# Expert products of a mixture-of-experts layer: fp32 operands against split, scaled fp16 operands

## The diff under test

The expert weights are multiplied by a scale for each expert (of `w1`) or for the whole (`w2`), computed on the chip from sums of squares, and split into an fp16 part and an fp16 remainder; y and the hidden values are split in the same way. Each fp32 product becomes three fp16 products (remainder x high, high x remainder, high x high). The gates are multiplied by the inverse scales.

- Weights are now loaded twice in pieces into a small buffer: once for ScalarE's sums of squares (`ssq0` to `ssq5`), once to be split (`split0` to `split5`: ScalarE writes the high part, VectorE the remainder). These steps are set into ORDER between the `f0` and `f1` steps.
- Per expert, ScalarE still rectifies and squares, with the square written as fp16. VectorE squares the rectified rows a second time, in fp32, and GpSimd subtracts one from the other to get the low half.
- Per element, ScalarE empties the transposed y twice (fp32 and fp16) and GpSimd forms the remainder; the first `up` waits for it.
- In `e3`, `up2` moves ahead of `down0`, and so on: two `up` stand ahead of each `down`.

```diff
 ORDER (excerpts; added lines and the changed last one)
+p0 ssq0 / ssq1 / ssq2 / ssq3 ssq4      (between gelu1 of f0 and proj_q of a1)
+p0 ssq5 / norms back                   (around max0..max2 of b0)
+p0 split0                              (after exp2 of b0)
+p0 split1 / split2 / split3            (up to int1_T of f1)
+p0 split4 / split5                     (after gelu0, after ffn1_1 of f1)
-e3 up0 up1 rank down0 gates up2 down1 up3 down2 up4 down3 up5 down4 up6 down5 up7 down6 up8 down7 down8
+e3 up0 up1 rank up2 down0 gates up3 down1 up4 down2 up5 down3 up6 down4 up7 down5 up8 down6 down7 down8

 SyncE, loads
-            for dst, src in ((moe1_sb[:], moe1_t), (moe2_sb[:], moe2_t)):
-                load(dst, src, s_moe_in)
+            for n in range(2 * GROUPS):
+                if n >= 2:
+                    sp.wait_ge(s_ssq, ssq_steps(n - 1))
+                load_moe(n)
             sp.wait_ge(s_prep_pool, 1)
             for b in range(BUFS):
                 load_values(b)
             load_context(3)
+            for n in range(2 * GROUPS):
+                if n < 2:
+                    sp.wait_ge(s_ssq, ssq_steps(2 * GROUPS - 1 + n))
+                else:
+                    sp.wait_ge(s_split_lo, split_steps(n - 1))
+                load_moe(n)

 TensorE, expert
                 if kind == "up":
                     if k == 0:
-                        pe.wait_ge(s_moe_in, 32)
+                        pe.wait_ge(s_split_hi, split_steps(2 * GROUPS))
+                        pe.wait_ge(s_split_lo, split_steps(2 * GROUPS))
                         Bb.wait_drained(pe, u, ("moe_T", 0))
+                        pe.wait_ge(s_y_lo, u + 1)
...
                     for m in range(2):
+                        rows = slice(at + m * 128, at + (m + 1) * 128)
                         for c in range(2):
-                            last = mm(up_ps[:, m * S:(m + 1) * S], moe1_sb[:, c, at + m * 128:at + (m + 1) * 128],
-                                      y_t[:, c, u % BUFS, :], start=c == 0, stop=c == 1)
+                            for left, right in ((moe1_lo, y_hi), (moe1_hi, y_lo), (moe1_hi, y_hi)):
+                                last = mm(up_ps[:, m * S:(m + 1) * S], left[:, c, rows], right[:, c, u % BUFS, :],
+                                          start=c == 0 and left is moe1_lo, stop=c == 1 and right is y_hi and left is moe1_hi,
+                                          skip_group_check=True)
                     last.then_inc(s_up, 1)
                 else:
-                    pe.wait_ge(s_sq, g + 1)
+                    pe.wait_ge(s_hidden_hi, g + 1)
...
                     for t in range(2):
                         for m in range(2):
-                            last = mm(down_ps[:, t * 256:(t + 1) * 256], relu_sb[:, g % HIDDEN_BUFFERS, m, t * 128:(t + 1) * 128],
-                                      moe2_sb[:, m, at:at + 256], start=m == 0, stop=m == 1)
+                            for right in (moe2_lo, moe2_hi):
+                                mm(down_ps[:, t * 256:(t + 1) * 256], hidden_hi[:, g % HIDDEN_BUFFERS, m, t * 128:(t + 1) * 128],
+                                   right[:, m, at:at + 256], start=t == 0 and m == 0 and right is moe2_lo, stop=False,
+                                   skip_group_check=True)
+                    pe.wait_ge(s_hidden_lo, g + 1)
+                    for t in range(2):
+                        for m in range(2):
+                            last = mm(down_ps[:, t * 256:(t + 1) * 256], hidden_lo[:, g % HIDDEN_BUFFERS, m, t * 128:(t + 1) * 128],
+                                      moe2_hi[:, m, at:at + 256], start=False, stop=m == 1, skip_group_check=True)

 ScalarE
+                elif name.startswith("ssq"):
...
+                        nc.scalar.activation(piece, piece, ACT.Square, accum_out=moe_ssq[:, at:at + 1]).then_inc(s_ssq, 1)
+                elif name.startswith("split"):
...
+                        nc.scalar.activation(part, whole, ACT.Copy, scale=moe_scale[:, e:e + 1]).then_inc(s_split_hi, 1)
 (stage b, moe)
-                    drain(Bb, it, ("moe_T", 0), y_t[:, :, it % BUFS, :],
-                          Bb.bank(it, ("moe_T", 0))[:, :].rearrange("p (m n) -> p m n", m=2))
+                    nc.scalar.activation(y_t[:], turned, ACT.Copy, scale=Y_UP)
+                    drain(Bb, it, ("moe_T", 0), y_hi[:, :, it % BUFS, :], turned, scale=Y_UP)
 (expert)
-                nc.scalar.activation(hidden, banks[BANK["e", u, ("up", k)]][:, :], ACT.Relu).then_inc(s_relu, 1)
+                if g >= SQUARE_BUFFERS:
+                    act.wait_ge(s_squared, g - SQUARE_BUFFERS + 1)
+                r = rectified[:, g % SQUARE_BUFFERS]
+                nc.scalar.activation(r, banks[BANK["e", u, ("up", k)]][:, :], ACT.Relu, scale=RELU_DOWN).then_inc(s_relu, 1)
...
-                nc.scalar.activation(hidden, hidden, ACT.Square).then_inc(s_sq, 1)
+                nc.scalar.activation(hidden_hi[:, g % HIDDEN_BUFFERS].rearrange("p m n -> p (m n)"), r, ACT.Square).then_inc(s_hidden_hi, 1)

 GpSimd
+                elif name == "moe":
+                    Bb.wait_drained(pool, it, ("moe_T", 0))
+                    g.tensor_tensor(y_lo[:, :, it % BUFS, :], y_t[:], y_hi[:, :, it % BUFS, :], ALU.subtract).then_inc(s_y_lo, 1)
+            def expert(u, kind, k):
+                if kind != "up":
+                    return
+                n = u * ROUND + k
+                pool.wait_ge(s_hidden_hi, n + 1)
+                pool.wait_ge(s_squared, n + 1)
+                g.tensor_tensor(hidden_lo[:, n % HIDDEN_BUFFERS].rearrange("p m n -> p (m n)"), squared[:, n % SQUARE_BUFFERS],
+                                hidden_hi[:, n % HIDDEN_BUFFERS].rearrange("p m n -> p (m n)"), ALU.subtract).then_inc(s_hidden_lo, 1)

 VectorE
+                elif name.startswith("split"):
...
+                        v.scalar_tensor_tensor(lo[:, :, where], piece, moe_scale[:, e:e + 1], hi[:, :, where],
+                                               ALU.mult, ALU.subtract).then_inc(s_split_lo, 1)
+            def square(g):
+                if g >= SQUARE_BUFFERS:
+                    dve.wait_ge(s_hidden_lo, g - SQUARE_BUFFERS + 1)
+                dve.wait_ge(s_relu, g + 1)
+                r = rectified[:, g % SQUARE_BUFFERS]
+                v.tensor_tensor(squared[:, g % SQUARE_BUFFERS], r, r, ALU.mult).then_inc(s_squared, 1)
```

More of the change, by code:

```diff
@@ L26 @@
 HIDDEN_BUFFERS = 4
+SQUARE_BUFFERS = 2
+Y_UP = 2.0 ** 8
+WEIGHT_NORM = 0.99 * 2.0 ** 15
+RELU_DOWN = 2.0 ** -19
+GROUPS, GROUP = 3, 3
+PIECE = GROUP * 256
 SPINS = 2
@@ L122 @@
 k1 kv_re
+p0 ssq0
 f0 gelu1
+p0 ssq1
 a1 dft
@@ L127 @@
 k1 kv_im
+p0 ssq2
 f0 int2_T ffn2
 b0 qstats
+p0 ssq3 ssq4
 a1 proj_q
@@ L140 @@
 w1 spin2
+p0 ssq5
 b0 max0 max1 max2
 w1 spin106
+p0 norms back
 b0 max3
@@ L152 @@
 b0 exp2
+p0 split0
 w1 spin107
@@ L156 @@
 b0 exp3 mix0 exp4 exp5
+p0 split1
 f1 inverse
@@ L160 @@
 b0 mix1
+p0 split2
 f1 int1
@@ L163 @@
 b0 heads
+p0 split3
 f1 int1_T
@@ L168 @@
 f1 gelu0
+p0 split4
 w1 spin109
@@ L171 @@
 f1 amax0 ffn1_1
+p0 split5
 b0 moe
@@ L342, in place_fills @@
             fills.append((stage, it, (step.strip("0123456789"), int(step.strip("updown")))))
-        elif step == "wsum":
-            fills.append((stage, it, ("wsum", 0)))
+        elif step in ("wsum", "norms"):
+            fills.append((stage, it, (step, 0)))
     bank, before, latest = {}, {}, {}
@@ L440, in build @@
         lb_sb = sb("lb_sb", [P, E])
-        moe1_sb = sb("moe1_sb", [P, 2, (E + 1) * 256])
-        moe2_sb = sb("moe2_sb", [P, 2, (E + 1) * 256])
+        moe1_hi, moe1_lo, moe2_hi, moe2_lo = (
+            sb(n, [P, 2, (E + 1) * 256], FP16) for n in ("moe1_hi", "moe1_lo", "moe2_hi", "moe2_lo"))
+        moe_ssq = sb("moe_ssq", [P, (E + 1) + GROUPS])
+        moe_norm, moe_scale = (sb(n, [P, E + 2]) for n in ("moe_norm", "moe_scale"))
+        moe_power = sb("moe_power", [P, E + 2])
+        moe_ones = sb("moe_ones", [P, P])
+        moe_back = sb("moe_back", [P, E + 1])
+        gain_shared = sb("gain_shared", [P, 1])
         gains_sb = sb("gains_sb", [P, 4])
@@ L502, in build @@
         k_pad = sb("k_pad", [P, TILES * H, 64], FP16)
-        y_t = sb("y_t", [P, 2, BUFS, S])
-        relu_sb = sb("relu_sb", [P, HIDDEN_BUFFERS, 2, S])
+        y_t = sb("y_t", [P, 2, S])
+        y_hi, y_lo = (sb(n, [P, 2, BUFS, S], FP16) for n in ("y_hi", "y_lo"))
+        hidden_sb = sb("hidden_sb", [P, (HIDDEN_BUFFERS + 2 * SQUARE_BUFFERS) * 512])
+        moe_in = hidden_sb[:, 0:3072].rearrange("p (s k n) -> p s k n", s=2, k=2)
+        hidden16 = hidden_sb[:, 0:HIDDEN_BUFFERS * 512].bitcast(FP16).rearrange("p (v b m n) -> p v b m n", v=2, b=HIDDEN_BUFFERS, m=2)
+        hidden_hi, hidden_lo = hidden16[:, 0], hidden16[:, 1]
+        rectified, squared = (hidden_sb[:, at * 512:(at + SQUARE_BUFFERS) * 512].rearrange("p (b n) -> p b n", b=SQUARE_BUFFERS)
+                              for at in (HIDDEN_BUFFERS, HIDDEN_BUFFERS + SQUARE_BUFFERS))
```

(96 more changed lines are left out.)

31 lines of the change are left out of this document (22 added, 9 removed).

## The program it belongs to

```python
logits = einsum('btd,ed->bte', x, gate_w)
idx = top_k(logits + lb_bias, 2)
w = sigmoid(logits at idx);  w = w / (sum(w) + 1e-06)
hidden = square(relu(einsum('nd,ehd->neh', xf, w1)))       # 8 experts, 256 x 256 each
expert_out = einsum('neh,edh->ned', hidden, w2)
moe_out = einsum('ned,ne->nd', expert_out, we)             # we: w, zero where not chosen
shared = square(relu(x @ cfc.T)) @ cproj.T
x + tanh(g_ffn[1]) * (moe_out + shared)
```

## Baseline

| | |
|---|---|
| time, median of 3 runs | 321.3 us (321.13 to 321.62) |
| the profiled execution: span of the slowest core | 319.4 us |
| spans of the 8 cores | 317.3 to 319.4 us |
| granted TensorE clock, mean of each core | 0.962 to 0.979 of full |
| busy: TensorE | 281.3 us (88%) |
| busy: VectorE | 213.9 us (67%) |
| busy: ScalarE | 183.4 us (57%) |
| busy: GpSimd | 83.9 us (26%) |
| line 985 (`up` products), busy | 68.6 us |
| line 994 (`down` products), busy | 68.8 us |

### Its profile

How to read it: one execution, slowest core, us unless ns; L and a number is a source line. 1 busy time by engine, 2 the same in 40 slices (tenths; PEclk the granted TensorE clock), 3 DMA queues, 4 the chain that set the end, 5 groups by cost and what they waited for, 6 DMA issues and landing times.

```text
span 319.4 us, 5266 instructions; the slowest of 8 cores (317.3 to 319.4 us)
## 1 busy us (share of the span) xinstructions
PE 281.3 (88%) x1860; PEld 206.7 (65%) x1864; DVE 213.9 (67%) x575; ACT 183.4 (57%) x278; POOL 83.9 (26%) x260
## 2 busy tenths in 40 slices
PE   0873795698788899999799999999999999999995
PEld 0432542473346588776486977767888677888884
DVE  0249976868927997995677989964886761563232
ACT  1326777643677794546788563459685477233331
POOL 3643627206341111324311000743101034100000
PEclk9998597579999999999999999999999999999999
DMA  6999860000003000000120100000000000000000
GB/s 147 303 297 338 290 66 23 0 0 4 0 2 33 2 0 3 1 0 2 15 20 0 35 2 2 0 2 0 2 33 1 2 2 0 2 33 1 2 0 33
DMA packets 22475, 13.55 MB, mean 42 GB/s; under 512 B 17777, under 2 KB 21297, under 8 KB 21938
## 3 DMA queue, kind: packets, MB, share of 16 engines
q1 hardware_dynamic: 22450, 13.23, 15.7%
HBM read 12.18 MB, written 1.05 MB: 41 GB/s over the span
## 4 chain that ended last, share of the span: by engine, by line
PE 74%; DVE 11%; ACT 4%; POOL 4%; issue 3%; DMA 2%; SPq 1%; DVEq 0%; POOLq 0%; ACTq 0%
PE ps L994 20%; PE ps L985 19%; PE ps L825 4%; PE ps L816 4%; PE ps L793 4%; PE ps L860 3%; PE ps L775 3%; PE ps L920 3%; PE ps L927 2%; DVE q_pad L1572 2%; PE ps L881 2%; PE ps L765 2%; PE ps L850 2%; DMA ident_sb<-in_ident 2%; PE ps L908 1%
## 5 line engine op out<-in xcount | busy, mean ns | idle before, releaser
L994 PE MATMUL ps<-moe_sb,relu_sb 128*128 128x256 f32 x288 | 68.8, 383 | 0.0
L985 PE MATMUL ps<-y_t,moe_sb 128*128 128x256 f32 x288 | 68.6, 383 | 0.0
L994 PEld LDWEIGHTS ps<-moe_sb,relu_sb 128*128 128x128 f32 x288 | 53.4, 190 | 8.7 <-ACT relu_sb L1163 0.8
L985 PEld LDWEIGHTS ps<-y_t,moe_sb 128*128 128x128 f32 x288 | 53.5, 190 | 7.5 <-issue 0.2
L1650 DVE SCALAR_TENSOR_TENSOR x_all<-ps,gate,x_all 128x256 f32<-128x256 f32 x64 | 28.0, 479 | 34.3 <-PE ps L994 34.1
L1161 ACT ACTIVATE relu_sb<-ps 128x512 f32<-128x512 f32 x36 | 21.4, 594 | 46.1 <-PE ps L985 46.1
L1290 POOL TENSOR_SCALAR_AFFINE_SELECT probs<-probs 128x256 f32<-128x256 f32 (+1 forms) x48 | 23.1, 492 | 44.7 <-ACT probs L1027 43.0
L1572 DVE TENSOR_REDUCE q_pad<-ps 128x2 f16<-128x512 f32 (+1 forms) x48 | 30.1, 689 | 1.4 <-PE ps L775 1.3
L1027 ACT ACTIVATE probs<-ps 128x512 f32<-128x512 f32 x48 | 25.0, 602 | 5.5 <-PE ps L775 5.5
L1027 ACT ACTIVATE q_t<-ps 128x1024 f16<-128x1024 f16 x16 | 16.2, 1023 | 15.0 <-PE ps L816 15.0
L742 PE MATMUL ps<-ident_sb 128*128 128x512 bf16 x54 | 17.2, 435 | 8.4 <-DVE identh_sb L1345 8.4
(11 more groups left out here) (186 smaller groups left out, 509.8 us busy)
## 6 DMA issues: line engine op xcount, KB each, us to landing
moe_sb<-in_moe_t SPq DMA_DIRECT2D x2, 2304.0 KB, 18.4
probs<-in_w_t SPq DMA_DIRECT2D x2, 1024.0 KB, 10.4
x_all<-in_x SPq DMA_DIRECT2D x4, 256.0 KB, 13.2
ctx_all<-in_ctx_in SPq DMA_DIRECT2D x4, 256.0 KB, 6.8
v_all<-in_ctx_in SPq DMA_DIRECT2D x8, 128.0 KB, 5.1
out_x<-x_all SPq DMA_DIRECT2D x4, 256.0 KB, 2.4
wkv_sb<-in_wkv_t SPq DMA_DIRECT2D x1, 512.0 KB
b_sb<-in_b SPq DMA_DIRECT2D x1, 512.0 KB, 7.8
```

The source lines that it names most:

```text
L985: last = mm(up_ps[:, m * S:(m + 1) * S], moe1_sb[:, c, at + m * 128:at + (m + 1) * 128], y_t[:, c, u % BUFS, :], start=c == 0, stop=c == 1)
L994: last = mm(down_ps[:, t * 256:(t + 1) * 256], relu_sb[:, g % HIDDEN_BUFFERS, m, t * 128:(t + 1) * 128], moe2_sb[:, m, at:at + 256], start ...
```

## Forecast, written ahead of the run

The prediction took TensorE to bound the kernel from about 115 us on. From 321.3 us it took 22 of gain and added 10 (preparation 7, splitting y 2, gate stalls 1): 309 us, range 301 to 319.

## Timing with the edit

The edit cost 16.5% of the run time.

The kernel became slower: 375.67 us median (371.03 to 382.93, 4 runs) against 321.46 us before (321.13 to 365.65, 4 runs), a ratio of 1.1645 with a 95% interval of 1.1562 to 1.1727. The profiled execution has a span of 374.6 us; its cores took 365.4 to 374.6 us.

What follows compares the result with a forecast made beforehand.

Steps and rivals of the forecast that it cites:

- TensorE bounds the kernel, and the expert step falls from 1.73 to 1.31 us: From about 115 us TensorE sets the pace; twelve fp16 products save 0.42 us a step, 30 us over 72 steps.
- The gain of 22 us: Expert steps: 14 of 15 us counted for the last two batch elements, 8 of 15 for the first two.
- VectorE nearly becomes the limit there.: First two batch elements: VectorE, busy 34 of 40 us, gets 12 us of squares, so 8 of 15 us gain count.
- Preparation of the weights: 7 us.: Before 115 us: summing and splitting weights on ScalarE and VectorE start the experts 7 us later.
- about a third falls in gaps or earlier: Weight preparation: share of two 11 us ScalarE passes and 12 us of VectorE taken as hidden, leaving 7 us delay.
- The splitting of y, 2 us: Before each first up: a second emptying and a GpSimd subtraction, 0.6 us net for each of four elements.
- stalls at the gates, 1 us: Start of the last batch element: stalls behind the gate computation, 1 us added.
- The strongest way to a slower time, 324 us: Fuller ScalarE and VectorE delay experts 15 us; the low-half chain eats early gains; chance of slower 0.11.

## Looking back

### Why the prediction was wrong

**The main cause.** The prediction was 309 us, a gain of 12; measured were 375.67. The low half of the squared rows, a VectorE square and a GpSimd subtraction for each of 36 experts, costs 37.7 us: with it left out of the changed kernel and TensorE doing the same number of products, cores 0 to 3 took 329.3 instead of 367.0 us. The preparation of the weights costs another 20.8 (346.2 us with it left out). Against them stand 18.3 us of gain (a kernel before with a quarter of its expert products left out took 303.22 instead of 321.55 us). From the 318.8 us of cores 0 to 3 before, that is 318.8 - 18.3 + 20.8 + 37.7 = 359.0; the 8 us missing to 367.0 are not isolated. They lie early. With the emptying of the transposed y, once for each of the four batch elements, as milestone, the kernel without the low half takes 8 us more from the first y to the third than the one with a quarter left out (132.3 against 124.1 on core 0), and behind the last y the two take the same 29.9 us, so the changed order of the last experts is none of it. What is left to explain them is the splitting of y, the extra factor of the gates, the lower clock, and costs that, taken one at a time, need not add up.

**TensorE bounds the kernel, and the expert step falls from 1.73 to 1.31 us.** The step of 12 products measured 1.31 us. Behind the last y, where TensorE stands in front alone, the time fell by 6.8 us on core 0 (37.5 to 30.7). Over the whole, the 30 us of products saved are worth 18.3 when nothing is added. The gain of 22 us in the prediction's sum is these 30 less 8 for the added squares, so the products' part stood in it at its full size. Full TensorE had a second limit just beneath it: with products worth 23 us left out between first and last y, that stretch shrank by only 10. The prediction also took VectorE's 8 busy us of 20, read from 280 to 300 us, for the experts of the last two batch elements. They hold for the last element alone: before the change VectorE was busy 22.9 of the 42 us from 240 to 282 us, where the third element's experts run.

**"VectorE nearly becomes the limit there."** This is the step that failed: what the low half costs. The prediction compared sums of busy time, 34 of 40 us plus 12 us of squares for the first two batch elements, and so took 7 of their 15 us of gain away, and 1 of the 15 of the last two: 8 us for what measured 37.7. VectorE did not become the limit: it was busy only 155 of the 207.7 us from first to last y after the change. Each engine goes through one list in order, and the change put into VectorE's and GpSimd's lists, at every up, an instruction that waits for ScalarE's rectified rows, and through them for TensorE's up, where both had gone past before; each down has a wait for GpSimd's subtraction. Those waits, with one column of work left, cost 17.7 us. TensorE seldom stands at a down, though: on core 0 of the changed kernel 6 of the 36 downs held it, 9.8 us in all, by the list of its waits (us in total, times, longest):

```profile
PE ps L1076 <- POOL hidden_sb L1431: 9.8, 6, 5.0
```

Between first and last y TensorE was idle 42.7 us, against 18.3 with the low half left out. So 14.6 of the 24.4 us more ended with something else than a subtraction, and the second case below shows how other work is held up that stands behind these instructions in the lists. It also depends on the place. With the low half left out, the three intervals from one y to the next were 8.7, 19.1 and 8.3 us shorter (65.4, 66.9 and 39.4 us); there the experts share the lists with attention. Behind the last y, where nine experts run with little else, it was 0.8. One case on core 0 of the changed kernel, in the timeline by engine (start us, duration us, and in brackets the idle time before and who ended it):

```profile
216.83 0.58 ACT L1271 ACTIVATE hidden_sb<-ps 128x512 f32<-128x512 f32 x1
...
217.50 0.63 ACT L1276 ACTIVATE hidden_sb<-hidden_sb 128x512 f16<-128x512 f32 x1
...
217.65 1.40 DVE L678 TENSOR_TENSOR raw_kv<-mat_kv 128x256 f32<-128x256 f32 x4
219.07 0.69 DVE L698 TENSOR_TENSOR raw_kv<-raw_kv 128x512 f32<-128x512 f32 x1
...
220.28 0.68 DVE L1806 TENSOR_TENSOR hidden_sb<-hidden_sb 128x512 f32<-128x512 f32 x1
...
221.11 1.15 POOL L1431 TENSOR_TENSOR hidden_sb<-hidden_sb 128x512 f16<-128x512 f32 x1 [9.81 <-DVE hidden_sb L1806]
...
222.32 1.03 PE L1076 MATMUL ps<-moe_hi,hidden_sb 128*128 128x256 f16 x4 [3.09 <-POOL hidden_sb L1431]
```

ScalarE has rectified by 217.4, VectorE's square stands behind other work of its list until 220.28, GpSimd's subtraction behind the square, and TensorE is idle 3.09 us in the middle of a down. The converse, VectorE idle because GpSimd's list was held by the subtraction: VectorE's statistics of the attention's layer norm first, then GpSimd, then VectorE again:

```profile
194.49 0.25 DVE L1551 BATCH_NORM_AGGREGATE mv_b<-bn_b 128x2 f32<-128x6 f32 x2
...
197.90 1.16 POOL L1431 TENSOR_TENSOR hidden_sb<-hidden_sb 128x512 f16<-128x512 f32 x1 [10.71 <-DVE hidden_sb L1806]
199.14 0.22 POOL L1417 TENSOR_SCALAR st_b<-mv_b 128x2 f32<-128x2 f32 x1
199.45 0.72 POOL L1335 TENSOR_TENSOR st_b<-st_b,powers 128x2 f32<-128x2 f32 x1
...
200.28 0.74 DVE L1753 TENSOR_SCALAR q_sb<-x_all,mv_b,st_b 128x256 f32<-128x256 f32 x2 [2.52 <-POOL st_b L1335]
```

The statistics are there at 194.74, but the layer norm's small GpSimd steps (0.22 and 0.72 us), on the attention's chain, stand behind the subtraction, which waits for its square, and start at 199.14.

**The work of the low half.** It was priced at 0.68 us a square, and GpSimd's subtraction at nothing in the sum. On top of the waits the squares cost 8.9 us and the subtractions 11.1. The subtraction takes 1.16 us, and VectorE instructions with operands in SBUF that meet it are held until about its end: five of the 36 squares on core 0 took 1.14 to 1.23 us instead of 0.68. Over all VectorE instructions beside a subtraction, 7 us are lost there. The Trainium skill, "GPSIMD Engine Reference", section 8 (Key points), says that GpSimd shares its SBUF interfaces with VectorE, with contention for VectorE instructions in a 2-port mode or with two SBUF inputs; the trace agrees as far as it shows the operands: squares, which read two, are delayed, and VectorE's 48 maximum reductions out of PSUM, ten of them beside a subtraction for 0.3 us or more, all took 0.68 to 0.70 us.

**Preparation of the weights: 7 us.** It is 20.8, the second step that failed. The sizes were right (VectorE 11.7 us measured, 12 reckoned; ScalarE's passes 10.0 and 10.5, 11 reckoned). Wrong was the share that reaches the path: of 34 us of added work it was taken to be a fifth and is three fifths. The 7 does not follow from "about a third falls in gaps or earlier" either: that leaves 23 of the 34, near the 20.8, and 7 is two thirds of a single pass. The trace shows where the time may go: the VectorE part waits in its own list for the ScalarE part, 10.0 us idle beside 11.7 us of work. That, and a granted clock of 0.82 from 80 us to the first y, where it is 1.00 with the preparation left out, were not tried apart from the rest.

**The splitting of y, 2 us, and stalls at the gates, 1 us.** Not measured by themselves; they lie within the 8 us that are left over.

**The strongest way to a slower time, 324 us.** It named a start 15 us later (19.2 on core 0) and the chain rectify, square, subtract, down, and took the chain to eat only gain. The low half costs 38 us, twice the whole gain. The chain by itself, TensorE waiting for the subtraction, is 9.8 us of it; that the same instructions hold up other work in the lists is in none of the prediction's cases.

**The clock.** Between first and last y the granted clock was at its full level (1.00, 2.4 GHz) before and 0.92 on average after, that is about a sixth of the stretch at the lower level (1.2 GHz). On core 3 from 280 to 300 us after, TensorE was busy 11.9 of 20 us and the granted clock 0.74. In the case at 222 us above, TensorE was idle 3.09 us, the granted clock was 0.50 from 222.3 to 223.4 us, and the four products took 1.03 us; at the full level four take 0.60. From first to last y on core 0 TensorE was busy 165.0 us (clock 0.92) against 153.5 with the low half left out (0.97), for the same products: 11.5 us more at the lower clock. The 37.7 us of the low half hold this too; how much of it reaches the end was not tried.

### What to carry to other kernels

When one engine is 100% busy and another at 75 to 85%, ask what the time would be with that engine cheaper and nothing added: leaving a quarter of the expert products out gave 18 of 30 us here, and that is the budget for everything that the change adds. An instruction added to the in-order list of another engine can cost more than its duration if it waits for a third engine: read what stands behind it in the list at the place where it is inserted, not the sums of busy time. The same square and subtraction cost 36 us where attention shared the lists and under 1 us where the experts ran alone. A prologue that hands each piece from one engine to the next can cost the second engine its wait as well as its work.

### What the runs showed of the hardware

- A GpSimd subtraction of 128x512 (fp32 and fp16 in, fp16 out) takes 1.16 us, a VectorE square of the same size 0.68. The Trainium skill, "GPSIMD Engine Reference", section 4.1 (Engine selection), has GpSimd about 2 times slower for operations with two inputs. For these two, whose types differ, the trace has 1.7, and that is the figure to use here.
- In the kernel with the work of the low half but not its waits, a VectorE instruction of 0.17 us (128x2) that began together with that subtraction took 1.18 us and ended 0.02 us after it. In the changed kernel a square that began 0.56 us after the subtraction took 1.15 us instead of 0.68 and ended 0.55 us after it. What is left of the subtraction sets the delay, not a shared rate. Here are a subtraction and a square, core 0 of the changed kernel:

```profile
350.26 1.16 POOL L1431 TENSOR_TENSOR hidden_sb<-hidden_sb 128x512 f16<-128x512 f32 x1 [2.56 <-DVE hidden_sb L1806]
...
350.82 1.15 DVE L1806 TENSOR_TENSOR hidden_sb<-hidden_sb 128x512 f32<-128x512 f32 x1
```

- It goes the other way too. On core 0 of the changed kernel a subtraction that began while VectorE worked on two operands in SBUF took 2.07 us instead of 1.16, and ended 1.01 us after the second of these VectorE instructions, which kept their 0.68 us:

```profile
242.10 2.07 POOL L1431 TENSOR_TENSOR hidden_sb<-hidden_sb 128x512 f16<-128x512 f32 x1 [10.38 <-DVE hidden_sb L1806]
...
241.88 0.68 DVE L1563 TENSOR_TENSOR prod_sb<-prod_sb 128x512 f32<-128x512 f32 x1
242.48 0.68 DVE L1564 TENSOR_TENSOR prod_sb<-prod_sb 128x512 f32<-128x512 f32 x1
```

- Twelve fp16 products of 128x128 by 256 columns, with new weights for each, take 1.31 us, 0.109 each, and four fp32 products 1.73 us: an fp32 product of this shape is worth 3.96 fp16 products, so three for one saves a quarter of the time of these products.
